# Subtracting the layer norm's mean inside PSUM, and an uneven split of the last layer's columns

## What was changed

x is transposed before it is centred: four ordinary f32 products, with chunks of x as the stationary operand and the identity as the moving one, open the PSUM groups. Then four products of a constant matrix `share` (every entry -1/512) with `sum_diag` (the identity scaled by the row sums) add the negative mean to every column in the same banks. VectorE cuts the low bank at zero on its way to SBUF, ScalarE the high bank. x2 is written in one piece. For x3, whose sums come in two halves, ScalarE makes the diagonal of the first sum and VectorE adds that of the second. The last layer's columns are split 320 and 192 in place of 256 and 256, for the product with W, the scaling, the product with the adjacency, the addition and the store. The scaling, the product with the adjacency, the addition and the bias product use the same bounds.

```diff
+LAST = ((0, 320), (320, 512))
...
+        share = sb("share", [P, P])
+        sum_diag = sb("sum_diag", [P, 2, P])
...
-            for i in range(2):
+            for i, (a, b) in enumerate(LAST):
                 sp.wait_ge(S["x4_ready"], i + 1)
-                sp.dma_start(out_d[:, i * HALF:(i + 1) * HALF], x4[:, i * HALF:(i + 1) * HALF]).then_inc(S["stored"], 16)
+                sp.dma_start(out_d[:, a:b], x4[:, a:b]).then_inc(S["stored"], 16)
...
             def spread_of(n, x):
                 act.wait_ge(S[mean], 1)
-                act.wait_ge(S[("x2_ready", "x3_ready")[n]], 2)
-                act.activation(cen[:, HALF:D], x[:, HALF:D], ACT.Relu, bias=neg_mean[:, n:n + 1]).then_inc(S[high], 1)
                 act.activation(squares[:], x[:], ACT.Square, bias=neg_mean[:, n:n + 1], accum_out=ssq[:, n:n + 1]).then_inc(S[ssq_done], 1)
+                act.wait_ge(S[turned], 2)
+                act.activation(flat(cen_t[:, 2:4, :]), cen_banks[1][:, 0:HALF], ACT.Relu).then_inc(S[t_ready], 1)
...
+            act.wait_ge(S["x3_ready"], 1)
+            act.activation(sum_diag[:, 1, :], ident[:], ACT.Copy, scale=tot[:, 1, 0:1]).then_inc(S["diag3_low"], 1)
             spread_of(1, x3)
...
+            dve.memset(share[:], -1.0 / D).then_inc(S["share_ready"], 1)
...
-            def center(n, x):
-                dve.wait_ge(S[x_ready], 2)
-                dve.tensor_scalar(neg_mean[:, n:n + 1], tot[:, n, 0:1], tot[:, n, 1:2], -1.0 / D, ALU.add, ALU.mult).then_inc(S[mean], 1)
-                dve.wait_ge(S[mean], 1)
-                dve.tensor_scalar(cen[:, 0:HALF], x[:, 0:HALF], neg_mean[:, n:n + 1], 0.0, ALU.add, ALU.max).then_inc(S[low], 1)
-                for i in range(2):
-                    dve.wait_ge(S[turned], i + 1)
-                    dve.tensor_copy(flat(cen_t[:, 2 * i:2 * i + 2, :]), cen_banks[i][:, 0:HALF]).then_inc(S[t_ready], 1)
+            def cut_low(turned, t_ready):
+                dve.wait_ge(S[turned], 1)
+                dve.tensor_scalar(flat(cen_t[:, 0:2, :]), cen_banks[0][:, 0:HALF], 0.0, None, ALU.max).then_inc(S[t_ready], 1)

             dve.wait_ge(S["conv1_done"], 1)
-            for i in range(2):
-                h = slice(i * HALF, (i + 1) * HALF)
-                dve.scalar_tensor_tensor(x2[:, h], ps_a[:, h], 1.0, x1[:, h], ALU.mult, ALU.add,
-                                         accum_out=tot[:, 0, i:i + 1]).then_inc(S["x2_ready"], 1)
-            center(0, x2)
+            dve.scalar_tensor_tensor(x2[:], ps_a[:], 1.0, x1[:], ALU.mult, ALU.add, accum_out=tot[:, 0, 0:1]).then_inc(S["x2_ready"], 1)
+            dve.wait_ge(S["x2_ready"], 1)
+            dve.tensor_scalar(sum_diag[:, 0, :], ident[:], tot[:, 0, 0:1], None, ALU.mult).then_inc(S["diag2"], 1)
+            dve.tensor_scalar(neg_mean[:, 0:1], tot[:, 0, 0:1], -1.0 / D, None, ALU.mult).then_inc(S["mean2"], 1)
+            cut_low("cen2_turned", "cen2_t_low")
...
-            center(1, x3)
+            dve.wait_ge(S["x3_ready"], 2)
+            dve.wait_ge(S["diag3_low"], 1)
+            dve.scalar_tensor_tensor(sum_diag[:, 0, :], ident[:], tot[:, 1, 1:2], sum_diag[:, 1, :], ALU.mult, ALU.add).then_inc(S["diag3"], 1)
+            dve.tensor_scalar(neg_mean[:, 1:2], tot[:, 1, 0:1], tot[:, 1, 1:2], -1.0 / D, ALU.add, ALU.mult).then_inc(S["mean3"], 1)
+            cut_low("cen3_turned", "cen3_t_low")
...
+            def turn_halves(x, ready, counts):
+                for i in range(2):
+                    pe.wait_ge(S[ready], counts[i])
+                    for c in range(2):
+                        pe.matmul(cen_banks[i][:, c * P:(c + 1) * P], x[:, (2 * i + c) * P:(2 * i + c + 1) * P], ident[:],
+                                  start=(c == 0), stop=False)
+
+            def center_halves(ready, done):
+                pe.wait_ge(S[ready], 1)
+                pe.wait_ge(S["share_ready"], 1)
+                for i in range(2):
+                    for c in range(2):
+                        last = pe.matmul(cen_banks[i][:, c * P:(c + 1) * P], share[:], sum_diag[:, 0, :], start=False, stop=(c == 1))
+                    last.then_inc(S[done], 1)
...
             keep_warm(4, ps_s)
-            turn(cen, cen_banks, ("cen2_low", "cen2_high"), "cen2_turned")
-            keep_warm(2, ps_s)
+            turn_halves(x2, "x2_ready", (1, 1))
+            center_halves("diag2", "cen2_turned")
...
             keep_warm(11, ps_s)
-            turn(cen, cen_banks, ("cen3_low", "cen3_high"), "cen3_turned")
-            keep_warm(2, ps_x)
+            turn_halves(x3, "x3_ready", (1, 2))
+            center_halves("diag3", "cen3_turned")
             pe.wait_ge(ld_w3, 16)
-            for i in range(2):
-                h = slice(i * HALF, (i + 1) * HALF)
+            for i, (a, b) in enumerate(LAST):
                 for c in range(DC):
-                    pe.wait_ge(S["cen3_t_ready"], c // 2 + 1)
-                    last = pe.matmul(w3_banks[i][:, 0:HALF], cen_t[:, c, :], w3[:, c, h], start=(c == 0), stop=(c == DC - 1))
+                    pe.wait_ge(S[("cen3_t_low", "cen3_t_high")[c // 2]], 1)
+                    last = pe.matmul(w3_banks[i][:, 0:b - a], cen_t[:, c, :], w3[:, c, a:b], start=(c == 0), stop=(c == DC - 1))
                 last.then_inc(S["w3_done"], 1)
```

More of the change, by code:

```diff
@@ L149, in gnn_stack @@
         x2 = r1
-        cen = r2
         cen_t = r3[:].rearrange("p (c n) -> p c n", c=DC)
@@ L189, in gnn_stack @@
         names = """ld_ints ld_smalls ld_x ld_wv ld_split ld_u ld_vt ld_rows ld_bias3 stored
-            iota_ready ident_ready eq_ready mix_w_ready gate_w_ready warm_ready eps_ready
+            iota_ready ident_ready eq_ready mix_w_ready gate_w_ready share_ready warm_ready eps_ready
             var0 std0 rstd0 cen0_ready cen0_turned h_t_ready norm_ready gate_z gate_e dstm_rows gate_hi_rows gate_lo_rows
@@ L198, in gnn_stack @@
             deg_ready deg_std deg_inv norm_row_ready norm_turned norm_t_ready norm_turned2 norm_adj_ready
-            x2_ready mean2 cen2_low cen2_high cen2_turned cen2_t_ready ssq2 std2 rstd2 u_done low_ready q_done low_t_ready
-            l2_done x3_ready mean3 cen3_low cen3_high cen3_turned cen3_t_ready ssq3 std3 rstd3 w3_done y_low y_high l3_done x4_ready
+            x2_ready mean2 diag2 cen2_turned cen2_t_low cen2_t_high ssq2 std2 rstd2 u_done low_ready q_done low_t_ready
+            l2_done x3_ready mean3 diag3_low diag3 cen3_turned cen3_t_low cen3_t_high ssq3 std3 rstd3 w3_done y_low y_high l3_done x4_ready
             table_ready chain_v chain_g""".split()
@@ L430, in spread_of @@
             def spread_of(n, x):
-                mean, high, ssq_done, std_done = (("mean2", "cen2_high", "ssq2", "std2"), ("mean3", "cen3_high", "ssq3", "std3"))[n]
+                mean, turned, t_ready, ssq_done, std_done = (("mean2", "cen2_turned", "cen2_t_high", "ssq2", "std2"),
+                                                             ("mean3", "cen3_turned", "cen3_t_high", "ssq3", "std3"))[n]
                 act.wait_ge(S[mean], 1)
-                act.wait_ge(S[("x2_ready", "x3_ready")[n]], 2)
-                act.activation(cen[:, HALF:D], x[:, HALF:D], ACT.Relu, bias=neg_mean[:, n:n + 1]).then_inc(S[high], 1)
                 act.activation(squares[:], x[:], ACT.Square, bias=neg_mean[:, n:n + 1], accum_out=ssq[:, n:n + 1]).then_inc(S[ssq_done], 1)
+                act.wait_ge(S[turned], 2)
+                act.activation(flat(cen_t[:, 2:4, :]), cen_banks[1][:, 0:HALF], ACT.Relu).then_inc(S[t_ready], 1)
                 act.wait_ge(S[ssq_done], 1)
@@ L448, in _ @@
             act.wait_ge(S["w3_done"], 1)
-            act.activation(y_sb[:, 0:HALF], w3_banks[0][:, 0:HALF], ACT.Copy, scale=rstd[:, 3:4]).then_inc(S["y_low"], 1)
+            a, b = LAST[0]
+            act.activation(y_sb[:, a:b], w3_banks[0][:, 0:b - a], ACT.Copy, scale=rstd[:, 3:4]).then_inc(S["y_low"], 1)
         @block.vector
@@ L635, in _ @@
                 low1(k, 1)
-            def center(n, x):
-                mean, low, x_ready, turned, t_ready = (("mean2", "cen2_low", "x2_ready", "cen2_turned", "cen2_t_ready"),
-                                                       ("mean3", "cen3_low", "x3_ready", "cen3_turned", "cen3_t_ready"))[n]
-                dve.wait_ge(S[x_ready], 2)
-                dve.tensor_scalar(neg_mean[:, n:n + 1], tot[:, n, 0:1], tot[:, n, 1:2], -1.0 / D, ALU.add, ALU.mult).then_inc(S[mean], 1)
-                dve.wait_ge(S[mean], 1)
-                dve.tensor_scalar(cen[:, 0:HALF], x[:, 0:HALF], neg_mean[:, n:n + 1], 0.0, ALU.add, ALU.max).then_inc(S[low], 1)
-                for i in range(2):
-                    dve.wait_ge(S[turned], i + 1)
-                    dve.tensor_copy(flat(cen_t[:, 2 * i:2 * i + 2, :]), cen_banks[i][:, 0:HALF]).then_inc(S[t_ready], 1)
-            dve.wait_ge(S["conv1_done"], 1)
-            for i in range(2):
-                h = slice(i * HALF, (i + 1) * HALF)
-                dve.scalar_tensor_tensor(x2[:, h], ps_a[:, h], 1.0, x1[:, h], ALU.mult, ALU.add,
```

(45 more changed lines are left out.)

## The program it belongs to

```python
h = maximum(layernorm(x), 0)          # (x - mean) / sqrt(var + 1e-5), per row of 512
x = x + L2(h)   # relu(A @ (((h @ U) * s) @ Vt) + bias), U 512x64, A the 128x128 weighted adjacency
h = maximum(layernorm(x), 0)
x = x + L3(h)   # relu(N @ (h @ W.T + b)), W 512x512, N the 128x128 normalised adjacency
```

## Baseline

| | us |
|---|---|
| median of 3 runs (91.84 to 92.08) | 92.08 |
| the profiled execution's own time | 91.69 |
| its span in the profile | 89.9 |
| TensorE busy in the span | 85.5 |
| VectorE busy | 61.8 |
| ScalarE busy | 49.4 |

### One profiled run, no edit

How to read it: one execution, slowest core, us unless ns; L and a number is a source line. 1 busy time by engine, 2 the same in 40 slices (tenths; PEclk the granted TensorE clock), 3 DMA queues, 4 the chain that set the end, 5 groups by cost and what they waited for, 6 DMA issues and landing times.

```text
span 89.9 us, 1185 instructions
## 1 busy us (share of the span) xinstructions
PE 85.5 (95%) x391; PEld 62.7 (70%) x391; DVE 61.8 (69%) x152; ACT 49.4 (55%) x99; POOL 8.4 (9%) x29
## 2 busy tenths in 40 slices
PE   5999999999999999999999999999999999999970
PEld 3754778774468888595888887688888875767830
DVE  0499999929678899939499998379997017154040
ACT  6069880389988799527599470299800006306200
POOL 6478400000000000000000000420000000000000
PEclk9999999999999999999999999999999999999998
DMA  2699999999999930000480089980000000000003
GB/s 35 194 351 268 378 398 388 389 382 384 365 227 363 385 141 0 0 0 0 130 344 0 15 313 369 363 339 1 0 0 0 7 0 0 0 0 0 0 0 117
DMA packets 8468, 14.94 MB, mean 166 GB/s; under 512 B 1164, under 2 KB 1420, under 8 KB 8463
## 3 DMA queue, kind: packets, MB, share of 16 engines
q1 hardware_dynamic: 8461, 14.87, 47.9%
q10 hardware_dynamic: 2, 0.00, 0.0%
HBM read 14.61 MB, written 0.26 MB: 165 GB/s over the span
## 4 chain that ended last, share of the span: by engine, by line
PE 93%; DVE 2%; issue 1%; ACT 0%; DVEq 0%
PE ps_t L698 17%; PE ps_o L676 5%; PE ps_g L712 4%; PE ps_a L724 4%; PE ps_b L754 4%; PE ps_o L793 4%; PE ps_s L909 2%; PE ps_s L676 2%; PE ps_o L852 2%; PE ps_o L851 2%; PE ps_o L853 2%; PE ps_a L839 2%; PE ps_a L840 2%; PE ps_a L853 2%; PE ps_a L852 2%; PE ps_o L844 2%
## 5 line engine op out<-in xcount | busy, mean ns | idle before, releaser
L478 DVE TENSOR_TENSOR w_lo<-w,w_hi 128x1024 fp32r<-128x1024 f32 x18 | 20.8, 1218 | 0.0
L315 ACT CAST w_hi<-w 128x1024 fp32r<-128x1024 f32 x18 | 17.9, 1064 | 0.0
L698 PE MATMUL ps_t<-pair_oh,type_n 128*128 128x512 f32 x64 | 16.6, 403 | 0.0
L698 PEld LDWEIGHTS ps_t<-pair_oh,type_n 128*128 128x128 f32 x64 | 11.7, 188 | 3.0 <-issue 0.5
L309 ACT ACTIVATE type_n<-type_oh,norm_hl 128x256 fp32r<-128x256 f32 x16 | 7.1, 497 | 4.0 <-DVE type_oh L466 3.9
L461 DVE TENSOR_SCALAR pair_oh<-iota,keys 128x512 fp32r<-128x512 f32 x16 | 6.7, 482 | 0.0
L434 ACT ACTIVATE r<-r,neg_mean 128x256 f32<-128x256 f32 x1 | 0.5, 508 | 10.1 <-DVE neg_mean L641 10.1
L298 POOL TENSOR_TENSOR r<-h_hl 128x256 f32<-128x256 f32 x2 | 1.4, 738 | 47.4 <-DVE h_hl L623 47.4
L472 DVE TENSOR_SCALAR type_n<-iota,keys,norm_hl 128x256 fp32r<-128x256 f32 x16 | 5.5, 405 | 0.0
L676 PE MATMUL ps_o<-zeros 128*128 128x256 bf16 x23 | 4.3, 363 | 1.1 <-DVE zeros L489 1.1
L676 PEld LDWEIGHTS ps_o<-zeros 128*128 128x128 bf16 x23 | 2.9, 131 | 2.0 <-DVE zeros L489 1.1
(11 more groups left out here) (278 smaller groups left out, 176.3 us busy)
## 6 DMA issues: line engine op xcount, KB each, us to landing
w<-in_conv SPq DMA_DIRECT2D x10, 1024.0 KB, 11.1
wkq<-in_wkq SPq DMA_DIRECT2D x4, 256.0 KB, 3.9
wv<-in_wv SPq DMA_DIRECT2D x1, 1024.0 KB, 7.4
w<-in_w SPq DMA_DIRECT2D x1, 1024.0 KB, 7.7
r<-in_x SPq DMA_DIRECT2D x1, 256.0 KB, 2.6
bias<-in_biases SPq DMA_DIRECT2D x1, 256.0 KB, 9.5
out<-h SPq DMA_DIRECT2D x2, 128.0 KB, 1.7
rows<-in_rows SPq DMA_DIRECT2D x1, 132.0 KB
```

The lines of the kernel that those rows point to most:

```text
L315: act.copy(flat(w_hi[:, c, :]), flat(w[:, c, :])).then_inc(done, 1)
L478: dve.tensor_tensor(flat(w_lo[:, c, :]), flat(w[:, c, :]), flat(w_hi[:, c, :]).bitcast(F32), ALU.subtract).then_inc(done, 1)
L698: last = pe.matmul(ps_t[i][:], type_n[:, c % NORM_RING, j, i * P:(i + 1) * P], pair_oh[:, c, :], start=(c == 0 and j == 0), stop=(c == EC ...
```

## Timing with the edit

The kernel now needs 1.9% more time.

| | before | after |
|---|---|---|
| median, us (4 runs each) | 92.08 (91.84 to 92.29) | 93.80 (93.53 to 94.24) |
| the profiled execution's own time, us | 91.69 | 93.80 |
| its span, us | 89.9 | 92.0 |
| TensorE busy, us | 85.5 | 87.7 |

The ratio after to before is 1.0186, 95% interval 1.0149 to 1.0222: the change made the kernel slower by 1.7 us in the medians.

What follows compares the result with a forecast made beforehand. It took one dependent chain through TensorE, with VectorE and ScalarE between its products, as the bound. Third layer +1.1, last layer +1.15 and tail -0.25 made +2.0 us on 92.08 us: 94.0 us, range 93.3 to 94.6.

Steps and rivals of the forecast that it cites:

- Twelve records in place of two before the first bank can be cut: Third and last layer, TensorE ahead of the first bank's cut: ten more records cost about 1.25 us in each layer.
- Taking the centring off the chain gives 0.19 us and 0.1 us, since the warm-up products gate TensorE: Start of the transposes: TensorE would start hardly earlier, gaining 0.19 us in the third layer and 0.1 us in the last.
- ScalarE's cut of the second bank comes 0.05 us late in the third layer: Third layer: the second bank, cut by ScalarE, may come another 0.05 us late.
- The diagonal hides behind the products: Both layers: making the diagonal hides behind TensorE's products; no time was counted for it.
- The split 320 and 192 shortens the tail by 0.25 us: Last tail: VectorE's 0.50 us and TensorE's 0.71 us shrink about a tenth each, the final add too, some 0.25 us together.
- The wider first part fits: Last tail: the wider first part of the columns fits before the shortened last part; no time was counted for it.
- The two warm-up products that go give nothing: The two warm-up products that the change removes stood in the shadow of a copy, so they give nothing.
- The strongest way to the other side: Fixed-matrix products at half spacing, warm-ups not gating: each layer loses 0.2 us, the tail repays it, 92.0 us; chance faster 0.04.

## Review

### Why the prediction was right

In this part a warm-up is one of the products of zeros ahead of each layer's turn of x (four in the third layer, eleven in the last), a record is one entry of the trace for a TensorE instruction, the cut is the relu on the way from PSUM to SBUF, and the stretch runs from the end of the second convolution to the end of the last addition, measured in one trace of each kernel.

The prediction was 94.0 us, slower by 2.0 us, on the ground that ten more TensorE records stand on the chain in each of two layers while the centring that goes had hardly been on it. Measured were 93.80 us and +1.7 us, on the stretch +1.81 us. **The main cause is the added TensorE work on the chain between x and the relu**: with four transposes in place of the eight products, and everything else of the change kept (the mean then isn't subtracted), the kernel took 91.51 us, 0.6% less than the kernel before (ratio 0.9937, interval 0.9915 to 0.9960), and the time between warm-ups and cut was 0.23 us in place of 1.35 us, in both layers. Before the change it had been 0.36 and 0.31 us.

Point by point:

- **Twelve records in place of two before the first bank can be cut.** Right in count. The size was somewhat off: 0.125 us a record was read from four transposes in 0.66 us, but the twelve records took 1.35 us of the chain, 0.112 us each. Ten of them cost 1.12 us a layer and not 1.25. This is the term that was mis-sized most, 0.26 us over both layers. The Trainium skill, "Perfetto Trace Analysis", section "Transposes", says that a transpose should be issued as a transpose and not as an ordinary matmul. The traces agree: a 128x128 f32 transpose is one record of 0.115 us (two in 0.23 us), an f32 product with the identity is two of 0.112 us. The form that adds in PSUM pays that factor for x, and then four more products for the mean. Of the twelve records, four belong to the second bank and stand ahead of the first cut only through the order of the products.
- **Taking the centring off the chain gives 0.19 us and 0.1 us, since the warm-up products gate TensorE.** Right in mechanism, a little too large in the third layer, and for the 0.1 us of the last layer no row was given, so that it fits is in part luck: with the added records gone, the third layer was 0.14 us and the last 0.08 us shorter than in the kernel with the split alone. Without the warm-ups the changed kernel gained 1.29 us on the stretch; the kernel before gained 0.01 us there. So the change did have an earlier start to offer, the warm-ups hid it, and even with it the kernel stayed at 92.62 us, ratio 1.0045 to the kernel before (interval 1.0021 to 1.0070).
- **ScalarE's cut of the second bank comes 0.05 us late in the third layer.** Wrong: the cut was done at 78.03 us, and the product with U ran from 77.78 us without a gap and took 1.08 us of the chain against 1.07 us before. The wait comes only when the first bank is closed earlier; with the products ordered bank by bank, TensorE did wait for that cut.
- **The diagonal hides behind the products.** Right: in the third layer it was complete at 75.28 us, and the first product that reads it began at 76.56 us; in the last layer it was complete at 82.32 us and first read at 83.42 us.
- **The split 320 and 192 shortens the tail by 0.25 us.** Right, 0.03 us too large: the tail, from the end of the product with W on, fell from 1.80 us to 1.58 us, and the split alone made the kernel faster by 0.35% (ratio 0.9965, interval 0.9944 to 0.9987). The wider first part fits, with nothing left over: its product with the adjacency ends at 88.87 us and the last product starts at 88.92 us.
- **The two warm-up products that go give nothing.** Not tried by itself; in the third layer of the kernel before they ended at 76.28 us, and the product with U began at 76.45 us, behind a copy of 0.43 us; the cut that stands there after takes 0.44 us.

Expected were 1.1 + 1.15 - 0.25 = 2.0 us; measured on the stretch 1.00 + 1.03 - 0.22 = 1.81 us. Mean in PSUM without the split measured 2.05 us on the same stretch. The records were counted 0.26 us too dear, and ScalarE's 0.05 us did not come. Against that, the gain at the start (0.29 us counted, 0.22 us measured) and the tail were counted too large as well, 0.10 us together. The misses have opposite signs, so the sum was 0.19 us off where its largest term was 0.26 us off, and that is luck. The strongest way to the other side, products at half the spacing and warm-ups that no longer gate the start, met neither condition: the records stood 0.112 us apart, and x2 lay ready for 0.70 us behind the warm-ups.

### What to carry to other kernels

- Moving an elementwise step from VectorE to TensorE could have helped here only if VectorE's step had ended the wait and TensorE's time had been cheaper. Count TensorE's records (in these traces an f32 product is two and a transpose one), and look at which of the two gates opened last before the change: here a row of warm-up products ended within 0.2 us of the step that was removed.
- When partial results are handed over bank by bank, close the first bank before working on the second. The same eight products in that order gave back 0.50 us of 15.68 us on the stretch, by one trace of each.
- A split of columns with the larger part first, as wide as its products stay hidden behind the second part's scaling, shortens a dependent tail: with the split alone 0.24 us of 1.80 us here.

### What the runs showed of the hardware

- In a row of f32 products, records with 128 stationary and 128 moving columns followed one another in 0.112 us at full clock, and so did records with only 64 moving columns (the product with U: eight records in 1.08 us, of which the last alone lasts 0.28 us). Fewer moving columns than 128 bought nothing. Records with 192 moving columns took 0.163 us (eight in 1.30 us), with 256 0.22 us (eight in 1.74 us) and with 320 0.27 us (eight in 2.15 us). A floor at the weight load would fit: the Trainium skill, "TensorE: Matmul & The Clock Gate", section "LDWEIGHTS (loading the stationary operand)", gives the ns of a weight load as its columns divided by 1.2, which makes 107 ns for 128 columns, an estimate. The spacing agrees with it as a floor; the record of one weight load is longer here, 0.19 us, and overlaps the next. The one product here with 64 stationary columns has weight-load records of 0.13 us, 0.06 us less, but only two records, too few to read their spacing. So the cause of the floor isn't shown: no run varied the stationary columns alone.
- TensorE's clock, not the chain, was what the fifteen warm-up products of the kernel before paid for. Without them the trace at full clock was as short as before, 13.86 us against 13.87, but six of ten executions ran at a mean granted clock of 0.930 to 0.946 and took 4 to 7 us longer. The changed kernel without the same products kept 0.997 or more in ten of ten, with 16 product records where the other has 4 transposes in each layer. Ahead of the transposes TensorE's products had paused for 0.45 us and 1.16 us in the first; ahead of the products with x for less than 0.1 us in the second. The clock's fall itself was not traced (only an execution at full clock was), and whether the shorter waits or the products kept it up stays open.
